# Expert layer 2: the high activations times both halves of w2 in one 512-column matmul

**Trace summary.** The page is one execution under the profiler, slowest core; times in us unless marked ns, Lnnn a source line. Parts: engine busy times, 40 slices in busy tenths (PEclk is TensorE's granted clock), DMA queues, the critical chain, the costliest instruction groups (busy, mean ns, idle before and its releaser), DMA issues.

```text
span 877.6 us, 21858 instructions
## 1 busy us (share of the span) xinstructions
PE 815.5 (93%) x6976; PEld 779.2 (89%) x6976; DVE 687.6 (78%) x1195; ACT 605.6 (69%) x1073; POOL 393.5 (45%) x368
## 2 busy tenths in 40 slices
PE   3947999999999999989999999999999999999864
PEld 1436999999999998989999999999999999999854
DVE  6687888888988889877777777777877777777496
ACT  3824666676757676868777788777788777787631
POOL 2207677777777775113333223333223333223264
PEclk9968999999999999999999999999999999999977
DMA  9923222222222215746666666666666667665587
GB/s 297 365 105 118 84 68 84 72 78 70 80 72 78 66 61 186 285 169 222 240 239 241 232 210 218 244 238 244 228 218 216 238 238 241 233 212 201 163 285 246
DMA packets 85769, 162.08 MB, mean 185 GB/s; under 512 B 26672, under 2 KB 56752, under 8 KB 75760
## 3 DMA queue, kind: packets, MB, share of 16 engines
q1 hardware_dynamic: 78928, 143.08, 48.0%
q0 software_dynamic: 6816, 18.69, 6.0%
HBM read 115.88 MB, written 33.18 MB: 170 GB/s over the span
## 4 chain that ended last, share of the span: by engine, by line
PE 87%; DVE 7%; issue 2%; DMA 2%; ACT 1%; POOL 0%; SPq 0%; DVEq 0%; ACTq 0%
PE ps L692 28%; PE ps L899 26%; PE ps L810 12%; PE ps L748 5%; PE ps L782 3%; PE ps L758 3%; PE ps L955 2%; PE ps L884 2%; PE ps L767 2%; PE ps L710 1%; PE ps L797 1%; DMA xn<-x 1%; PE ps L834 1%; PE ps L702 1%; PE ps L739 1%
## 5 line engine op out<-in xcount | busy, mean ns | idle before, releaser
L692 PE MATMUL ps<-arena_r 128*128 128x256 f32 (+1 forms) x2064 | 262.3, 285 | 0.4 <-ACT xn L591 0.4
L692 PEld LDWEIGHTS ps<-arena_r 128*128 128x128 f32 x2064 | 250.8, 192 | 4.8 <-issue 0.6
L899 PE MATMUL ps<-arena_r 128*128 128x256 f32 x1872 | 232.6, 284 | 0.9 <-DVE gn_t L1315 0.9
L899 PEld LDWEIGHTS ps<-arena_r 128*128 128x128 f32 x1872 | 228.9, 193 | 0.9 <-issue 0.9
L477 POOL TENSOR_TENSOR fence_out<-eps_col 128x1 f32<-128x1 f32 x39 | 77.7, 1991 | 304.4 <-DVE arena_f L1245 304.4
L537 ACT ACTIVATE arena_r<-arena_f 128x2048 fp32r<-128x2048 f32 x78 | 145.4, 1916 | 0.0
L625 ACT ACTIVATE arena_f<-ps,arena_f 128x256 f32<-128x256 f32 x156 | 65.4, 470 | 90.5 <-PE ps L899 85.1
L810 PE MATMUL ps<-arena_r 128*128 128x128 f32 x1024 | 120.5, 276 | 0.0
L810 PEld LDWEIGHTS ps<-arena_r 128*128 128x128 f32 x1024 | 116.9, 192 | 0.0
L1261 DVE TENSOR_TENSOR arena_r<-arena_f,arena_r 128x2048 fp32r<-128x2048 f32 x39 | 89.4, 2291 | 34.5 <-ACT arena_r L537 34.5
L544 ACT ACTIVATE arena_r<-arena_f 128x512 fp32r<-128x512 f32 x128 | 77.0, 629 | 48.6 <-DVE arena_f L1146 45.4
(11 more groups left out here) (145 smaller groups left out, 1108.1 us busy)
## 6 DMA issues: line engine op xcount, KB each, us to landing
arena_f<-w SPq DMA_DIRECT2D x78, 1024.0 KB, 5.0
xs_rows<-spare_rows SPq DMA_DIRECT2D x39, 258.0 KB, 3.7
arena_f<-xs_rows SPq DMA_DIRECT2D x39, 258.0 KB, 2.6
pair_chunk<-xn SPq DMA_DIRECT2D x32, 256.0 KB, 2.5
arena_f<-pair_rows SPq DMA_DIRECT2D x16, 512.0 KB, 5.1
arena_f<-b SPq DMA_DIRECT2D x39, 128.0 KB, 3.0
xn<-x SPq DMA_DIRECT2D x8, 512.0 KB, 8.9
x_chunk<-xn SPq DMA_DIRECT2D x32, 128.0 KB, 2.0
```

The costliest lines, as they stand in the source:

```text
L692: last = pe.matmul(out_ap, lhs(a), rhs(b), start=start and n == 0, stop=stop and n == 2, **kw)
L899: last = pe.matmul(ps[:, 2 + hp, o * SLOT:(o + 1) * SLOT], w1_r[par][:, a, at:at + P], xs_r[:, b, k * SLOT:(k + 1) * SLOT], start=(m == 0 ...
```

**Timings so far.**

| | before |
|---|---|
| time, median of 3 runs | 878.24 us (877.22 to 878.96) |
| the profiled execution | 879.42 us, span 877.6 us |
| mean granted clock of TensorE | 0.973 |
| TensorE matmul busy | 815.5 us (93%), 6976 matmuls |
| TensorE weight load busy | 779.2 us (89%) |
| VectorE busy | 687.6 us (78%) |
| ScalarE busy | 605.6 us (69%) |
| 340 to 840 us (slots): TensorE, VectorE, ScalarE busy | 485.58, 377.49, 388.61 us of 500 |

**Task.**

```python
h = jax.nn.relu(jnp.einsum('nd,edh->neh', x_flat, w1) + b1)
y = jnp.einsum('neh,eho->neo', h, w2) + b2
out_flat = jnp.einsum('ne,neo->no', dense_gate, y)   # the two best of 8 experts for each token
```

**Modification.** The pass of high by high and that of high by low share their stationary operand, so they become one matmul with 512 moving columns (256 of the high half of w2, 256 of the low one); its two results go side by side into a whole PSUM bank. The pass of low by high is accumulated on the first half. Each row half of a slot now has a bank of its own (6 and 7), used by every slot, so layer 2 waits for the sums of the slot before instead of those of two slots before. VectorE adds the bias to the second half, gates it, and then adds the gated first half with two more operations. A small matmul of the group norm moves from bank 6 to bank 1.

```diff
-                wait(pe, s["ys_sb"], sl - 1)
+                wait(pe, s["ys_sb"], sl)
                 for hc in range(FC):
                     if hc % 2 == 0:
                         pe.wait_ge(s["h_l"], sl * (FC // 2) + hc // 2 + 1)
                     for j in range(SJ):
                         at = hc * SLOT + j * P
-                        last = parts(ps[:, 6 + par, j * D:(j + 1) * D], lambda a: h_r[:, a, at:at + P],
-                                     lambda b: w2_r[par][:, b, hc * D:(hc + 1) * D], hc == 0 and j == 0, hc == FC - 1, skip_group_check=True)
+                        pe.matmul(ps[:, 6 + j, :], h_r[:, 0, at:at + P], w2_r[par][:, :, hc * D:(hc + 1) * D],
+                                  start=(hc == 0), stop=False, skip_group_check=True)
+                        last = pe.matmul(ps[:, 6 + j, 0:D], h_r[:, 1, at:at + P], w2_r[par][:, 0, hc * D:(hc + 1) * D],
+                                         start=False, stop=(hc == FC - 1), skip_group_check=True)
...
-            pe.wait_ge(s["ys_sb"], 1)
-            pe.matmul(ps[:, 6, 0:2 * B * KC], C["group_mean"], gn_t[:, 0:2].rearrange("p a b c -> p (a b c)"),
+            pe.matmul(ps[:, 1, 0:2 * B * KC], C["group_mean"], gn_t[:, 0:2].rearrange("p a b c -> p (a b c)"),
...
-                V.tensor_tensor(ys.rearrange("p (j d) -> p j d", j=SJ), ps[:, 6 + par, :].rearrange("p (j d) -> p j d", j=SJ),
+                V.tensor_tensor(ys.rearrange("p (j d) -> p j d", j=SJ), ps[:, 6:6 + SJ, D:2 * D],
                                 b2_slot[:, par].unsqueeze(1).to_broadcast([P, SJ, D]), ALU.add).then_inc(s["ys_sum"], 1)
-                dve.wait_ge(s["ys_sum"], sl + 1)
+                dve.wait_ge(s["ys_sum"], 3 * sl + 1)
 
                 dve.wait_ge(s["pair_slot"], sl + 1)
                 for j in range(SJ):
-                    last = V.tensor_scalar(ys[:, j * D:(j + 1) * D], ys[:, j * D:(j + 1) * D], gate_slot[:, par, j:j + 1], None, ALU.mult)
+                    V.tensor_scalar(ys[:, j * D:(j + 1) * D], ys[:, j * D:(j + 1) * D], gate_slot[:, par, j:j + 1], None, ALU.mult).then_inc(s["ys_sum"], 1)
+                dve.wait_ge(s["ys_sum"], 3 * sl + 3)
+                for j in range(SJ):
+                    last = V.scalar_tensor_tensor(ys[:, j * D:(j + 1) * D], ps[:, 6 + j, 0:D], gate_slot[:, par, j:j + 1],
+                                                  ys[:, j * D:(j + 1) * D], ALU.mult, ALU.add)
                 last.then_inc(s["ys_sb"], 1)
```

More of the change, by code:

```diff
@@ L1313, in _ @@
             dve.wait_ge(s["gn_avg_psum"], 1)
-            gn(V.tensor_copy(gn_t[:, 2:4].rearrange("p a b c -> p (a b c)"), ps[:, 6, 0:2 * B * KC]))
+            gn(V.tensor_copy(gn_t[:, 2:4].rearrange("p a b c -> p (a b c)"), ps[:, 1, 0:2 * B * KC]))
             gn(V.tensor_tensor(var, head_mean, head_mean, ALU.mult))
```

**Effect.** The edit hardly moved the run time (-0.29%).

| | before | after |
|---|---|---|
| time, median of 20 runs each | 878.35 us | 875.64 us |
| ratio to before, 95% interval | | 0.9971 (0.9959 to 0.9983) |
| the profiled execution, its span | 879.42, 877.6 us | 874.97, 873.1 us |
| matmuls, busy TensorE | 6976, 815.5 us | 6352, 808.0 us |
| busy VectorE | 687.6 us | 718.0 us |

A forecast was written before the change was run, and what follows sets the result against it. The prediction took the expert stage, about 500 of the 878 us, to be bound by TensorE. It summed -1 us in the slots and +0.9 at the end to 878.3 us, no difference, range 871 to 883.

The forecast's parts named there:

- the step on which the sum rests: Layer 2 matmuls: 512 columns cost twice 256 (0.242 against 0.121 us), weight loads already hidden; gain 0.03 us a slot.
- -1: Layer 2 in the expert stage: 0.03 us gained in a slot, 1 us in 39 slots.
- +0.9: After the last slot, before the output stage: VectorE's added 0.85 us lie open, only there.
- VectorE's added work: Each slot: two more operations of 256 elements at 0.35 us and one wait between, about 0.85 us.
- The first low half of the activations: Each slot: pushed back from 613.57 to about 613.8 us, still before layer 2 starts at 614.45; TensorE doesn't wait.
- The new wait for the previous slot's sums: TensorE, each slot: this wait is over by the time layer 2 starts, so it costs nothing.
- The one to slower: VectorE's added operations cost 0.69 us each, TensorE waits some 0.2 us in 38 slots: 886 us; chance of slower 0.28.
- The one to faster: Layer 2: each matmul costs 0.014 us beside its columns; 624 saved give 9 us: 869 us; chance of faster 0.27.

**Why the prediction was wrong.**

The kernel took 875.64 us, 0.29% less than before; the prediction was 878.3 us and no difference. The range of 871 to 883 held the time, though the step on which the sum rests failed. (The terms -1 and +0.9 make 878.1 rather than 878.3, which changes nothing.)

**The step that failed: twice the columns cost twice the time, so the weight loads are hidden already.** The prediction set a 512-column matmul at 0.242 us and a 256 at 0.121, and got 0.03 us for each of the 39 slots. Measured, a slot gains 0.11 us (11.95 to 11.85; layer 2 alone from 5.84 to 5.73), so the term of -1 us for the slots was -4.2. The 0.242 was a group's length divided by six, and a group's first step is longer. The single matmuls of that group, in the attention stage of the kernel before, show it:

```profile
205.77 0.45 PE L748 MATMUL ps<-wkv,arena_r 128*128 128x512 f32 x1
...
206.06 0.39 PE L748 MATMUL ps<-wkv,arena_r 128*128 128x512 f32 x1
...
206.29 0.40 PE L748 MATMUL ps<-wkv,arena_r 128*128 128x512 f32 x1
...
206.52 0.40 PE L748 MATMUL ps<-wkv,arena_r 128*128 128x512 f32 x1
...
206.76 0.40 PE L748 MATMUL ps<-wkv,arena_r 128*128 128x512 f32 x1
...
206.99 0.39 PE L748 MATMUL ps<-wkv,arena_r 128*128 128x512 f32 x1
```

The first step is 0.29 us, the four after it 0.93 / 4 = 0.2325. With 0.2325 and 0.120 a pair comes to 0.3525, against 0.360 for three matmuls of 256: 0.12 us in a slot, very near the 0.11 that came. The trace before held the sign and the rough size of the gain. That it comes so near is in part luck: in the changed kernel the two kinds alternate, and the step after a 512 is 0.236 us on average and that after a 256 0.117, neither of them as in this group.

**The main cause of the gain: 16 of 48 weight loads in a slot are gone, and each cost about 6.5 ns of TensorE's time.** With the merge undone alone, layer 2 went back to 5.84 us. With only the loads halved to 64 stationary columns in the kernel before (42 of 48 matmuls, as many moving columns, half of a slot's rows left incomplete), it fell to 5.56. With the same cut in the changed kernel, which has 16 matmuls fewer, it is 5.55, so matmuls by themselves cost next to nothing. So the loads that the prediction called hidden were not quite hidden behind 256 columns. 16 x 6.6 ns = 0.11 us a slot, and the slots of the trace gave 4.2 us in all. The whole kernel gained 2.5 us (1.5 to 3.6); where the rest went is not shown.

The granted clock was 1.00 (2.4 GHz) from 420 to 800 us in both kernels and in all five experiments, so the clock plays no part in the slot. The Trainium skill, "TensorE: Matmul & The Clock Gate", section "Back-to-back issue gap", says that in a stream of loads and matmuls both set the spacing. The runs agree: a 256-column step went from 0.120 to 0.113 us when the load alone was halved. The Trainium skill gives in the same section N / 2.4 + 2.5 ns as the gap of an isolated matmul at full clock; by its 2.5 ns, removing 16 matmuls would be worth 0.04 us a slot (an estimate). The runs show 0.11, nearly all of it due to the size of the load. The Trainium skill, under the same title, section "LDWEIGHTS (loading the stationary operand)", puts a load at its columns / 1.2 ns, an estimate of 107 ns for 128 columns and 53 for 64. The first is close to the 113 ns that 256 columns take here and the second far below; the halved loads, which cost nothing that can be seen, fit.

**What was right.** VectorE's added work was set at 0.85 us and measured 0.9; that the sum fits is in part chance, as the two operations took 0.88 us instead of 0.70 and the wait before them 0.03 instead of 0.15. The first low half of the activations still ended 0.55 us before TensorE needed it. The new wait for the previous slot's sums never held TensorE: they were done at 607.67 us, layer 2 began at 611.01. That the 0.9 us would lie open only after the last slot, "before the output stage", is not borne out: TensorE's idle time there stayed at 4.1 us, since the normalising on ScalarE ends later than VectorE's added work. The 0.9 us does delay the last scatter, but whether it delays the end of the program is not shown. With the merge undone and VectorE's added work kept, the kernel took 878.34 us against 879.23 before, and a loss of 0.9 lies just outside the interval (3.0 us less to 0.8 more).

**The ways out that the prediction named.** The one to slower (each added operation on VectorE 0.69 us, TensorE waiting 0.2 us a slot) did not occur: the two took 0.88 us together. The one to faster (a cost of each matmul beside its columns, 0.014 us, 9 us in all) had the direction: the cost is 6.5 ns, and it hangs on the weight load rather than on the matmul.

**What to carry to other kernels.**

Where several matmuls share a stationary operand, count the weight loads: beside 256-column matmuls a full one cost 6.5 ns here, in runs of 512 columns 1 to 2 ns. Merging pays most when the wide matmuls run together: with all 512s of a slot ahead of its 256s the slot fell from 11.85 to 11.77 us, and with 512s alone, at the same number of columns (half of the low by high pass left out, low by low taken in its place), to 11.66. Take a matmul's pace from the starts of single matmuls and leave the first of a group out; here it was 0.06 to 0.08 us longer, and dividing a short group by its count hid three quarters of the effect.

**What the runs showed of the hardware.**

Halving the stationary operand of 42 matmuls in a slot, with the moving columns unchanged and half of the slot's rows incomplete, saved 0.28 us a slot and brought the kernel before from 879.23 to 868.18 us, more than the change studied. With the loads out of the way a column took 0.443 ns at a granted clock of 1.00. In long runs of 512 columns a matmul with a full load took no longer for each column (0.2265 us for 512), so there the load is hidden.

Why a full load costs 6.5 ns beside 256 columns stays open. Full loads can follow each other faster than the 0.120 us of the 256-column step, as a run of 128-column matmuls, each with its own load, in the attention stage of the kernel before shows:

```profile
202.17 3.77 PE L810 MATMUL ps<-arena_r 128*128 128x128 f32 x32
```

The next group starts at 205.77, so these step at (205.77 - 202.17) / 32 = 0.1125 us, a somewhat longer first step included. No run here separates a slower load from a slower stream. That an alternating pair pays for both loads, the 512's neighbour too, is measured, not explained.
